# Layer 1 attention: from transposed output plus turn-back to output on token rows, with residual rows tiled by batch pair

### What is the reference?

```python
h = h + _L0_attn_ref(_layernorm(h, axis=-1), ...)
h = h + _L0_ffn_ref(_layernorm(h, axis=-1), ...)
h = h + _L1_attn_ref(_layernorm(h, axis=-1), ...)
h = h + _L1_ffn_ref(_layernorm(h, axis=-1), ...)

def _L1_attn_ref(x, Wqk, bqk, gamma, beta, Wv, bv, rel_emb):
    qk = jax.nn.swish(jnp.einsum('bsd,de->bse', x, Wqk) + bqk)
    q = qk * gamma[0] + beta[0]
    k = qk * gamma[1] + beta[1]
    v = jax.nn.swish(jnp.einsum('bsd,de->bse', x, Wv) + bv)
    sim = jnp.einsum('bid,bjd->bij', q, k) * scale + bias
    attn = jnp.where(future, 0.0, laplacian_attn_fn(sim))
    return jnp.einsum('bij,bjd->bid', attn, v)
```

### What was edited?

In `attend1` the weights `at` are the stationary operand and the values the moving one (256 columns), so the output has tokens on partitions: per pair, two matmuls with 128 query rows each, two with 64 (the 37 remaining queries of each batch against the 128 main keys), and two of 37 keys by 64. The copy to xT on ScalarE and the transposes back on TensorE go. VectorE adds the result to h from PSUM in two instructions per pair. For that, h in layer 1 is laid out as 24 tiles of 128 rows: three per pair, one for the first 128 tokens of each batch and one for both remainders (rows 0 to 36 and 64 to 100). The two normalisations of layer 1 work on these 24 tiles, in groups of 6, 6, 6, 3, 3 (before: 22, in groups of 5, 6, 5, 3, 3). The load of h is issued as 20 DMAs (before: 4), the store to the output as 4 (before: 1), that of the normalised rows as 20 (before: 4). GpSimd zeroes the unused rows of h during the layer 0 experts.

```diff
+class PairRows:
+    rows, count = 128, 3 * (B // 2)
+    load_groups = norm_groups = (range(0, 6), range(6, 12), range(12, 18), range(18, 21), range(21, 24))
...
+    @staticmethod
+    def completed_by(t):
+        return 3 * ((t * TP + TP - 1) // PAIR) + 2
...
+    @staticmethod
+    def parts(tile_rows, token_rows, tiles):
+
+        p0, p1 = tiles.start // 3, tiles.stop // 3
+        inside = tile_rows.rearrange("r (p k) d -> r p k d", k=3)[:, p0:p1]
+        tokens = token_rows.rearrange("(p b s) d -> s p b d", b=2, s=SEQ)[:, p0:p1]
+        for b in range(2):
+            yield inside[:, :, b], tokens[0:MAIN, :, b]
+            yield inside[64 * b:64 * b + REM, :, 2], tokens[MAIN:SEQ, :, b]
...
-    normalise(nc, sem, m, "_2", on_sync=on_sync, loads=2, shared=True)
+    normalise(nc, sem, m, "_2", on_sync=on_sync, h_in=m.h1_in, loads=4, shared=True, lay=PairRows)
...
-        sp.dma_start(out.rearrange("(t p) d -> p t d", p=TP), m.h[:]).then_inc(m.rows_out, 16)
-        for tiles in GROUPS:
+        for rows, tokens in PairRows.parts(m.h[:], out, range(0, PairRows.count)):
+            sp.dma_start(tokens, rows).then_inc(m.rows_out, 16)
+        for tiles in PairRows.load_groups:
             wait_scaled(sp, tiles.stop - 1)
-            sp.dma_start(m.xrows.rearrange("(t p) d -> p t d", p=TP)[:, tiles.start:tiles.stop, 0:D],
-                         m.xn[:, tiles.start:tiles.stop]).then_inc(m.rows_out, 16)
+            for rows, tokens in PairRows.parts(m.xn[:], m.xrows[:, 0:D], tiles):
+                sp.dma_start(tokens, rows).then_inc(m.rows_out, 16)
...
-                h_t = m.h0[0:TOK].rearrange("(t p) d -> p t d", p=TP)
-                for g, ts in enumerate(GROUPS):
-                    sp.dma_start(m.h[:, ts.start:ts.stop], h_t[:, ts.start:ts.stop]).then_inc(m.h_in[g], 16)
+                sp.wait_ge(h_blank, 2)
+                for g, tiles in enumerate(PairRows.load_groups):
+                    for rows, tokens in PairRows.parts(m.h[:], m.h0[0:TOK], tiles):
+                        sp.dma_start(rows, tokens).then_inc(m.h1_in[g], 16)
...
                 def weigh_values(p):
+                    n, bank = p % 2, OB + 2 * (p % 2)
                     pe.wait_ge(attn, p + 1)
                     if p >= 2:
-                        pe.wait_ge(o_sb, p - 1)
+                        pe.wait_ge(added, p - 1)
                     for b in range(2):
-                        bank = OB + 2 * (p % 2) + b
+                        pe.matmul(ps[:, bank, b * D:(b + 1) * D], at[:, n, b * SEQ:b * SEQ + MAIN], v[:, p, b, :],
+                                  start=True, stop=True)
+                    for b in range(2):
+                        pe.matmul(ps[64 * b:64 * b + 64, bank + 1, 0:D], at[:, n, b * SEQ + MAIN:b * SEQ + MAIN + 64],
+                                  v[:, p, b, :], start=True, stop=False, skip_group_check=True)
+                    for b in range(2):
                         rows = slice(64 * b, 64 * b + REM)
-                        for c in range(DK):
-                            pe.matmul(ps[:, bank, c * SEQ:(c + 1) * SEQ], v[:, p, b, c * 128:(c + 1) * 128],
-                                      at[:, p % 2, b * SEQ:(b + 1) * SEQ], start=True, stop=False, skip_group_check=True)
-                            last = pe.matmul(ps[:, bank, c * SEQ + MAIN:(c + 1) * SEQ], v[rows, p, 2, c * 128:(c + 1) * 128],
-                                             at[rows, p % 2, PAIR:W], start=False, stop=True, skip_group_check=True)
+                        last = pe.matmul(ps[64 * b:64 * b + 64, bank + 1, 0:D], at[rows, n, PAIR:PAIR + 64], v[rows, p, 2, :],
+                                         start=False, stop=True, skip_group_check=True)
                     last.then_inc(o_ps, 1)
...
-                    if p >= 2:
-                        turn_back(p - 2)
...
                 def add_back(p):
-                    for t in tiles_of(p):
-                        dve.wait_ge(turned, t + 1)
-                        dve.tensor_tensor(m.h[:, t, :], m.h[:, t, :], ps[0:TP, TB + t % 2, 0:D], ALU.add).then_inc(added, 1)
+                    bank = OB + 2 * (p % 2)
+                    dve.wait_ge(o_ps, p + 1)
+                    dve.tensor_tensor(m.h[:, 3 * p:3 * p + 2, :], m.h[:, 3 * p:3 * p + 2, :],
+                                      ps[:, bank, :].rearrange("p (b d) -> p b d", b=2), ALU.add)
+                    dve.tensor_tensor(m.h[:, 3 * p + 2, :], m.h[:, 3 * p + 2, :], ps[:, bank + 1, 0:D], ALU.add).then_inc(added, 1)
...
-                def keep_out(p):
-                    act.wait_ge(o_ps, p + 1)
-                    bank = OB + 2 * (p % 2)
-                    pair = m.xT[:, :, p * PAIR:(p + 1) * PAIR].rearrange("p c (b t) -> p b c t", b=2)
-                    act.copy(pair, ps[:, bank:bank + 2, 0:2 * SEQ].rearrange("p b (c t) -> p b c t", c=DK))\
-                       .then_inc(o_sb, 1)
```

More of the change, by code:

```diff
@@ L57, with columns, turned, completes @@
     pass
+class FlatRows:
+    rows, count = TP, NT
+    load_groups, norm_groups = GROUPS, NORM_GROUPS
+    @staticmethod
+    def columns(xT, t):
+        return xT[:, :, t * TP:(t + 1) * TP]
+    @staticmethod
+    def turned(bank, t):
+        return bank[:, 0:DK * TP].rearrange("p (c t) -> p c t", c=DK)
+    @staticmethod
+    def completes(t):
+        return [t]
+    @staticmethod
+    def completed_by(t):
+        return t
+class PairRows:
+    rows, count = 128, 3 * (B // 2)
+    load_groups = norm_groups = (range(0, 6), range(6, 12), range(12, 18), range(18, 21), range(21, 24))
+    @staticmethod
+    def columns(xT, i):
+        p, kind = divmod(i, 3)
+        pair = xT[:, :, p * PAIR:(p + 1) * PAIR].rearrange("p c (b t) -> p c b t", b=2)
+        return pair[:, :, :, MAIN:SEQ] if kind == 2 else pair[:, :, kind, 0:MAIN]
+    @staticmethod
+    def turned(bank, i):
+        if i % 3 == 2:
+            return bank[:, 0:DK * 128].rearrange("p (c b t) -> p c b t", c=DK, b=2)[:, :, :, 0:REM]
+        return bank[:, 0:DK * 128].rearrange("p (c t) -> p c t", c=DK)
+    @staticmethod
+    def completed_by(t):
+        return 3 * ((t * TP + TP - 1) // PAIR) + 2
+    @staticmethod
+    def completes(i):
+        return [t for t in range(NT) if PairRows.completed_by(t) == i]
+    @staticmethod
+    def parts(tile_rows, token_rows, tiles):
[5 more added lines that the diff above has]
+            yield inside[64 * b:64 * b + REM, :, 2], tokens[MAIN:SEQ, :, b]
 def tokenise(nc, sem, m, d):
@@ L140, in _ @@
                         ts = GROUPS[g]
-                        sp.dma_start(m.h[:, ts.start:ts.stop], h0_t[:, ts.start:ts.stop]).then_inc(m.h_in[g], 16)
+                        sp.dma_start(m.h[0:TP, ts.start:ts.stop], h0_t[:, ts.start:ts.stop]).then_inc(m.h_in[g], 16)
             @block.tensor
@@ L278, in _, with normalise @@
                 norm_tokens(1)
-def normalise(nc, sem, m, tag, source=None, source_pe=None, use_pe=None, on_sync=None, loads=1, shared=False):
+def normalise(nc, sem, m, tag, source=None, source_pe=None, use_pe=None, on_sync=None, h_in=None, loads=1, shared=False,
+              lay=FlatRows):
     with ExitStack() as ctx:
@@ L290, in sb @@
             return ctx.enter_context(nc.sbuf_tensor(name + tag, shape, dt))
[L292 to L297, removed]
+        R, N = lay.rows, lay.count
+        groups = lay.norm_groups
+        h = m.h[0:R]
+        st = sb("stats", [R, N, 6])
+        mv = sb("mean_var", [R, N, 2])
+        std = sb("std", [R, N])
+        rstd = sb("rstd", [R, N])
+        shift = sb("shift", [R, N])
+        eps = sb("eps", [R, 1])
         eps_set, h_ready, st_done, mv_done, std_done, rstd_done, shift_done, xn_scalar, xn_vector, xp_ready, xT_ready = (
@@ L301, in normalise @@
         XB, BANKS = 2, 4
-        last_group = len(NORM_GROUPS) - 1
-        on_vector = [t for ts in NORM_GROUPS for t in (ts[3:] if len(ts) > 3 else ts[2:])] if shared else []
-        on_scalar = [t for t in range(NT) if t not in on_vector]
+        last_group = len(groups) - 1
+        on_vector = [t for ts in groups for t in (ts[3:] if len(ts) > 3 else ts[2:])] if shared else []
+        on_scalar = [t for t in range(N) if t not in on_vector]
         def wait_scaled(eng, t):
@@ L311, in wait_scaled @@
                 eng.wait_ge(xn_vector, n)
-        loaded_at = {ts.start: g for g, ts in enumerate(GROUPS)}
+        loaded_at = {ts.start: g for g, ts in enumerate(lay.load_groups)}
         with nc.Block() as block:
@@ L325, in statistics @@
                 def statistics(g):
-                    for i, t in enumerate(NORM_GROUPS[g]):
+                    for i, t in enumerate(groups[g]):
                         if source is not None:
@@ L329, in statistics @@
                             dve.wait_ge(h_ready, t + 1)
-                        elif t in loaded_at:
-                            dve.wait_ge(m.h_in[loaded_at[t]], 16 * loads)
-                        dve.bn_stats(st[:, t, :], m.h[:, t, :]).then_inc(st_done, 1)
```

(116 more changed lines are left out.)

### What did one profiled run look like?

The page is one execution under the profiler, slowest core; times in us unless marked ns, Lnnn a source line. Parts: engine busy times, 40 slices in busy tenths (PEclk is TensorE's granted clock), DMA queues, the critical chain, the costliest instruction groups (busy, mean ns, idle before and its releaser), DMA issues. The chain is left out here.

```text
span 1074.6 us, 19145 instructions
## 1 busy us (share of the span) xinstructions
PE 889.7 (83%) x6262; PEld 755.0 (70%) x6263; DVE 696.3 (65%) x1651; ACT 565.8 (53%) x1440; POOL 246.9 (23%) x246
## 2 busy tenths in 40 slices
PE   2748999999999862999999965979791269999996
PEld 1437888888887752788888853856591149999885
DVE  4656888888888643776776725456347836776672
ACT  0055898898898441556556525321151236655562
POOL 1401101101100002233333310045002044455422
PEclk9957999999999875999999995966555569999998
DMA  8229000000000373465565525500071026545521
GB/s 252 65 62 314 2 0 1 0 0 0 0 0 1 91 163 138 138 195 178 166 193 181 162 41 110 174 1 0 5 205 43 1 79 166 131 118 127 123 25 20
DMA packets 69181, 98.55 MB, mean 92 GB/s; under 512 B 12530, under 2 KB 56706, under 8 KB 68834
## 3 DMA queue, kind: packets, MB, share of 16 engines
q1 hardware_dynamic: 57618, 82.13, 25.5%
q0 software_dynamic: 11520, 15.88, 8.4%
HBM read 78.35 MB, written 21.87 MB: 93 GB/s over the span
## 5 line engine op out<-in xcount | busy, mean ns | idle before, releaser
L719 ACT ACTIVATE probs<-psum,neg_max 128x165 f32<-128x165 f32 x384 | 139.5, 483 | 23.8 <-DVE neg_max L622 23.1
L622 DVE TENSOR_REDUCE neg_max<-psum 128x3 f32<-128x495 f32 x128 | 85.4, 668 | 42.7 <-PE psum L509 41.0
L1298 PE MATMUL psum<-w,e_hT 128*128 x448 | 101.4, 379 | 1.1 <-ACT e_hT L1335 1.1
L1335 ACT ACTIVATE e_hT<-psum,b1T 128x128 f32<-128x128 f32 x224 | 60.8, 383 | 68.8 <-PE psum L1288 68.7
L2013 PE MATMUL psum<-e_xT,e_w_parts 128*128 128x512 f32 x384 | 93.6, 403 | 2.1 <-DVE e_xT L2080 2.1
L2026 PE MATMUL psum<-e_w_parts,e_hT_high 128*128 128x256 f32 x512 | 94.0, 284 | 0.0
L1298 PEld LDWEIGHTS psum<-w,e_hT 128*128 128x128 f32 x448 | 83.0, 190 | 11.5 <-issue 1.3
L1280 PE MATMUL psum<-w_split,e_xT 128*128 128x512 f32 x336 | 85.9, 405 | 6.1 <-DVE e_xT L1363 3.7
L2051 ACT ACTIVATE e_h<-psum,e_b1T 128x512 f32<-128x512 f32 x64 | 44.1, 689 | 82.6 <-PE psum L2013 75.6
L2013 PEld LDWEIGHTS psum<-e_xT,e_w_parts 128*128 128x128 f32 x384 | 73.5, 193 | 19.9 <-issue 2.5
L369 PE MATMUL psum<-ident,xn 120*128 120x120 f32 x176 | 46.7, 390 | 44.0 <-ACT xn L400 42.9
(11 more groups left out here) (277 smaller groups left out, 2018.0 us busy)
## 6 DMA issues: line engine op xcount, KB each, us to landing
w_raw<-in_w SPq DMA_DIRECT2D x28, 1024.0 KB, 5.0
expert_w<-in_w SPq DMA_DIRECT2D x16, 1024.0 KB, 7.6
w<-in_w SPq DMA_DIRECT2D x8, 1024.0 KB, 12.1
h<-h SPq DMA_DIRECT2D x6, 720.0 KB, 8.4
h<-h SPq DMA_DIRECT2D x6, 600.0 KB, 5.7
normed_rows<-xn SPq DMA_DIRECT2D x4, 720.0 KB, 6.9
out<-h SPq DMA_DIRECT2D x1, 2640.0 KB, 15.5
normed_rows<-xn SPq DMA_DIRECT2D x4, 600.0 KB, 8.1
```

The costliest lines, as they stand in the source:

```text
L622: dve.tensor_reduce(nmax[:, u % 4, :], ps[:, ST + u % 4, 0:3 * SEQ] .rearrange("p (s t) -> p s t", s=3), AX.X, ALU.max, negate=True)\
L719: x = act.activation(p[:, u % 4, :, s], ps[:, ST + u % 4, s * SEQ:(s + 1) * SEQ], ACT.Exp, bias=nmax[:, u % 4, s:s + 1])
L1298: last = pe.matmul(ps[:, YB + n, 0:D], hT[:, c, :], w2f[:, bass.ds(e * (FK * D) + c * D, D)], start=(c == 0), stop=(c == FK - 1))
L1335: last = act.activation(hT[:, f * 4 + c, :], ps[:, TB + f, c * 128:(c + 1) * 128], ACT.Gelu, bias=b1T[:, bass.ds(e * FK + f * 4 + c, 1)])
```

### What were the times without the change?

| | |
|---|---|
| median of 3 runs | 1078.46 us (1077.37 to 1080.36) |
| profiled execution, its own time | 1076.36 us |
| its span in the trace | 1074.6 us |
| busy: TensorE, its weight loads | 889.7 us (83%), 755.0 us (70%) |
| busy: VectorE, ScalarE, GpSimd | 696.3, 565.8, 246.9 us |
| mean granted TensorE clock | 0.865 of full |
| layer 1 attention: first score matmul to the last residual add | 704.6 to 774.8 us |
| granted clock, 704.59 to 762.90 us | 0.62 |

### What did the forecast say?

The prediction took TensorE at its low clock to bound the attention loop, with a VectorE floor near 5 us per pair. Attention -11, load of h +4 and normalisations +2 sum to -5 us: 1073.5 us, range 1064 to 1083.

### Faster or slower?

The kernel now needs 2.6% more time.

The changed kernel takes 1104.64 us (median of 10 runs, 1103.13 to 1105.83); the kernel before took 1077.92 us in its 10 runs beside it (1066.02 to 1082.44). The ratio is 1.0261, 95% interval 1.0224 to 1.0298: slower by about 27 us. The ratio is that of the fast runs, one of the ten of the kernel before being slow, and so is not the quotient of the two medians (1.0248). The profiled execution has a span of 1101.7 us, against 1074.6.

What follows compares the result with a forecast made beforehand.

Steps and rivals of the forecast that it cites:

- The load of h: Load before layer 1's first normalisation: 20 loads issue in 9 us, stage starts 6 us later, 2 come back: +4 us.
- The price of an issue: Load of h: each of the 20 loads estimated at 0.45 us to issue, 9 us in all; four had taken 3.33.
- the sum: Whole kernel: attention -11, load of h +4, two more tiles in each of two normalisations +2, giving -5 us.
- The strongest contrary case: Attention passes one by one with bubbles, gaining 5 us; 20 loads at 0.8 us cost 11: 1084 us; slower 0.18.
- Two more tiles in each normalisation: Layer 1's two normalisations: two more tiles in each, +2 us in all.
- the shorter wait for the data of h: Stage after the load of h: starts about 6 us later but waits less for data, so 2 us come back.
- The attention: Attention loop: average per pair from about 7.0 to about 6 us; with shorter start and end, about 11 us gained.
- the passes of TensorE: Attention loop: 12 passes of 256 columns per pair, low clock: 6 us one by one, near 4 if halves overlap.
- VectorE's floor: Attention loop, per pair: near 5 us from reciprocal 2.44, product 0.73, and 1.8 for reading scores and adding to h.
- the mix of clocks of the kernel before: Attention loop: 5.7 to 7.7 us per pair estimated at low clock; loop average from about 7.0 to about 6.

### Why was the prediction wrong?

The forecast was 1073.5 us, a range of 1064 to 1083 and 57% for faster; the kernel took 1104.6 us and was slower by 2.6%.

**The main cause.** The new layout moves each batch's 37 remainder rows in transfers of their own, and a transfer of 37 rows ran on one of the 16 DMA engines: while one was under way in the load, the DMA share was 0.07, that is 1.1 of 16 engines, and the rate 20 to 28 GB/s in load and stores, where the bursts of the wider transfers reached 340. The issuing engine stood behind them (single issues up to 3.2 us in the load of h, 11.7 us in the stores), and the next stage waits for it. The load of h grew from 5.2 to 27.9 us, and the second normalisation, with two stores in it, from 30.1 to 63.8. With these rows cut into pieces of 32 and 5, and nothing else changed, the kernel took 1060.2 us (0.9852 of the kernel before, interval 0.9836 to 0.9869); cut into 31 and 6, as many DMAs with the same bytes, it took 1102.9 us (one run). So the row count decides between 1.5% faster and 2.5% slower.

The Trainium skill states this rule (DMA: Bandwidth & Descriptors, section "Why a DMA increments its semaphore by 16 and not by 1"): a DMA runs on the largest number of engines up to 16 that divides the slowest dimension of both its sides. The traces agree: 37 rows and 31 rows crawl at about 24 GB/s, 32 and 128 rows do not. By that page of the Trainium skill, as an estimate, the 120-row tiles of the kernel before went over 15 engines; no run here tells 15 from 16.

**The load of h: +4 us forecast, +22.8 measured.** The forecast priced the 20 loads by their number, at 0.45 us each, and took it that the bytes flow as before. It never asked over how many engines each transfer goes; that step failed. The price of an issue was near: 30 of them took 12.7 us in the kernel with 32 and 5 rows, 0.42 us each. That the following stage waits for the last issue was right. With the slow transfers gone the stage is still 9.4 us longer than before, which is the price of 30 issues instead of 4 (12.7 us against 3.3); the other 13.4 us are the slow transfers.

**The stores: not in the sum, +33.7 us measured.** The larger failed step is an omission: the sum charged the second normalisation only for its two more tiles. But the store of h and that of the normalised rows, cut in the same way, stand in the same queue, and in the changed kernel the stage ended when the issuing engine had issued them: TensorE was done at 802.8 us, the last store was issued at 832.7, the next stage began at 833.2. With the slow transfers gone this stage is 33.7 us long against 30.1 before, and TensorE ends last in it again (790.2 us, next stage at 790.5).

**The other side.** The strongest contrary case named 20 loads that issue at 0.8 us each with a full queue, together with a smaller gain of the attention, and came to 1084 us; with the 2 us for more tiles, which it left out, it would have been 1086, outside the stated range. The loads were the right place (they issued at 1.3 us each); the mechanism, a queue held up by transfers on one engine, and its second site, the stores, were missing.

**Two more tiles in each normalisation: +2 us forecast.** Mis-sized a little: in the kernel with 32 and 5 rows the first normalisation is 0.7 us shorter than before and the second 3.6 us longer, +2.9 together. The first also holds the shorter wait for the data of h, which the forecast had put at 2 us under the load.

**The attention: -11 us forecast, -27.9 measured.** The direction held; the size did not. From pair to pair the kernel before took 7.03 us on average (49.2 us for seven, counted from the end of one pair's value products to the next pair's), the changed kernel 4.36 us in its steady state and 25.9 us for the seven; the forecast was about 6. Three things were mis-sized.

First, the passes of TensorE. The forecast gave one pair's value products 4 us at the low clock if the passes on 64 columns overlap, and 6 if they do not; they took 4.02, the lower end, and 2.22 at the high clock. At the high clock four passes of 128 by 64 fill 0.58 us (752.13 to 752.71), four of 128 by 128 fill 1.06 us (751.07 to 752.13), all with 256 moving columns. Single passes have the same length in the records (437 and 438 ns on average over the loop), so it is the overlap and not a shorter pass, as far as the modelled ends of matmuls show it. The Trainium skill (TensorEngine Tiling (Array Packing), Key Properties) says that different tiles of the array can run matmuls in parallel, and the trace agrees. (The 5.7 us that the forecast read for the value products of the kernel before are 5.5 in the pair it read, 732.99 to 738.50 us.)

Second, VectorE's floor, put near 5 us. In the steady state VectorE has no idle time and its pair takes 4.36 us: the reading of the scores and the two adds come to 1.6 us and not 1.8, and each instruction starts about 0.08 us before the one ahead of it has ended.

Third, the clock: the forecast reckoned with the mix of clocks of the kernel before, but that loop ran at a granted 0.59 and the changed one at 0.94, with VectorE as the bound. At the high clock the kernel before needed about 5.5 us per pair, so of the 23.3 us that the seven periods lost, about 10.7 (7 x 1.53, from 7.03 to 5.5) go with the clock and 12.6 (7 x 1.14, from 5.5 to 4.36, and the faster last pairs) with less work, by this estimate; the other 4.6 us are the first pair's products and the shorter end without turn-back.

Whether the change as such brings the higher clock is open. In the kernel before TensorE was busy almost without a gap from 715.9 to 742 us at 1.2 GHz before it was granted 2.4, and was back at 1.2 from 752.8 us; in the changed kernel the grant came 4 us after the first value product and stayed to the end of the loop, and in three more kernels with this loop the same stretch had 0.88 to 0.94. But there is one profile of the kernel before, its ten runs spread over 16 us and those of the changed kernel over 2.7, and no run here held the clock fixed.

**What is left without the slow transfers.** With the rows cut into 32 and 5 the four stretches differ from before by +9.4, -0.7, -27.9 and +3.6 us, together -15.6, and the kernel measured 15.6 us less than the kernel before (1060.2 against 1075.8). So the forecast of -5 us would have had the right sign there, but by errors that partly cancel, and 1060.2 lies below its range as well.

### What carries over to other kernels?

When a layout change cuts a transfer, look at the row count of each piece before counting bytes or DMAs: 37 rows in place of 120 cost more here than the whole gain of the attention, and 32 and 5 brought it back with more DMAs. Price the issuing engine too, where a stage ends on it: every store and load of the stage belongs to the sum, at 0.4 us an issue if the queue is free (30 issues in 12.7 us here), and with transfers of 37 rows ahead at up to 3.2 us for 74 KB and 11.7 us in the stores. A falling DMA share in a stage that moves the same bytes (0.68 to 0.31 and 0.74 to 0.27 here) is the first sign in the profile.

### What was not expected of the hardware?

A transfer of 74 KB in 37 rows held the queue for about 3.2 us, and the issuing engine with it: 43.8 us passed over the 20 stores of the normalised rows, where four stores of the same bytes had taken 18.9, a part of that in waiting for the rows. The wide transfers pay as well: in the slow stretches, at 20 to 28 GB/s, the trace shows one engine's rate and nothing else, and the bursts of up to 340 GB/s come only between.
